# A two-layer transformer on one core: a deeper software pipeline in the first layer, three query projections behind row tiles, and a new place for one unit's keys

## What was changed

In the first layer the list `order` puts three tiles of kind 1 ahead instead of two, and tiles of kind 2 one step later; VectorE normalises up to four tiles ahead; the first row statistics come in two parts; GpSimd adds the biases two tiles ahead; the last two transposes of kind 2 stand behind the first twelve products of the hidden layer; the unpacking of the first hidden weight moves one tile forward, that of the first down weight (`unpack2(0, 0, True)`) behind the last low parts. In the attention the last three projections (`LATE = 3`) run in twelve pieces behind the first twelve row tiles, where unread products stood; the remaining row tiles carry two unread products each, where the last five carried one. ScalarE takes these three projections between its sign and absolute-value passes, and GpSimd starts the next queries without waiting for all projections. Unit 1's keys are loaded once, into their place KS[:, 1], without waiting for the projections; KN, its ones and the later load of group 1 are gone. Lines that only renumber `rstd` are left out.

```diff
         order = [(1, 0), (1, 1)]
-        for t in range(TT):
-            if t >= 1:
-                order.append((2, t - 1))
-            if t + 2 < TT:
-                order.append((1, t + 2))
-        order.append((2, TT - 1))
+        order.append((1, 2))
+        for t in range(TT + 2):
+            if t >= 2:
+                order.append((2, t - 2))
+            if t + 3 < TT:
+                order.append((1, t + 3))
...
+        LATE = 3
...
-            sp.wait_ge(sem("proj_done"), len(PROJ))
-            load_group(KN, 1, "kn_loaded")
-            load_ones(KN)
+            load_group(KS[:, 1], 1, "kn_loaded")
...
-                if U < 4:
+                if U < 3:
                     keys((U + 6) % KVH)
...
                 pool.tensor_tensor(W0L[:, k], W0[:, k], f32(W0H[:, k]), ALU.subtract).then_inc(sem("w0l_done"), 1)
-            rstd(slice(2, TT), 2)
+                if k == 1:
+                    rstd(slice(2, QT), 2)
+            rstd(slice(QT, TT), 3)
...
-            for t in range(TT):
-                if t == TT - 1:
-                    low13(0, 0)
+            def bias0(t):
 
                 pool.wait_ge(sem("xn_done"), seq[(1, t)] + 1)
                 pool.tensor_tensor(X[:, t], X[:, t], BIAS0[:], ALU.add).then_inc(sem("bias_done"), 1)
-                rstd(slice(t, t + 1), 3 + t)
+
+            bias0(0)
+            bias0(1)
+            for t in range(TT):
+                rstd(slice(t, t + 1), 4 + t)
+                if t + 2 < TT:
+                    pool.wait_ge(sem("xn_done"), seq[(2, t)] + 1)
+                    bias0(t + 2)
+                if t == TT - 3:
+                    low13(0, 0)
...
-            pool.wait_ge(sem("ys_done"), len(PROJ))
+            pool.wait_ge(sem("ys_done"), PROJ.index(("q", 0, 1)) + 1)
             next_q(1)
...
+            high(seq[(1, 2)])
             for t in range(TT):
-                if t >= 1:
-                    high(seq[(2, t - 1)])
-                if t + 2 < TT:
-                    high(seq[(1, t + 2)])
+                if t >= 2:
+                    high(seq[(2, t - 2)])
+                if t + 3 < TT:
+                    high(seq[(1, t + 3)])
...
-                if t == TT - 2:
+                if t == TT - 3:
                     w_high(0, 0, True)
+            high(seq[(2, TT - 2)])
+            high(seq[(2, TT - 1)])
             w_high(1, 1, True)
-            high(seq[(2, TT - 1)])
...
-                while taken < len(PROJ) and taken < (3, 4, 5, 8, 12)[u]:
+                while taken < len(PROJ) and taken < min((3, 4, 5, 8, 12)[u], len(PROJ) - LATE):
...
             act.activation(RAWO[:], RAWO[:], ACT.Abs).then_inc(sem("abso_done"), 1)
+            take(9)
             act.wait_ge(sem("wf_loaded"), 16)
             act.activation(SGF[:], RAWF[:], ACT.Sign).then_inc(sem("sgf_done"), 1)
+            take(10)
+            take(11)
...
-            stats(2, TT)
+            stats(2, QT)
+            stats(QT, TT)
+            normalise(seq[(1, 2)], 2, 2)
+            normalise(seq[(1, 3)], 3, 2)
+            low(seq[(1, 2)])
             for t in range(TT):
-                if t + 2 < TT:
-                    normalise(seq[(1, t + 2)], t + 2, 2)
+                if 1 <= t < TT - 1:
+                    normalise(seq[(2, t - 1)], t - 1, 4 + t - 1)
                 dve.wait_ge(sem("y0_done"), t + 1)
                 dve.wait_ge(sem("bias_done"), t + 1)
                 dve.tensor_tensor(X[:, t], PS[:, 2 + t % 2], X[:, t], ALU.add).then_inc(sem("resid_done"), 1)
                 residual_stats(t, t)
-                if t >= 1:
-                    low(seq[(2, t - 1)])
-                if t + 2 < TT:
-                    low(seq[(1, t + 2)])
-                normalise(seq[(2, t)], t, 3 + t)
-                if t == TT - 3:
+                if t >= 2:
+                    low(seq[(2, t - 2)])
+                if t + 3 < TT:
+                    low(seq[(1, t + 3)])
+                if t + 4 < TT:
+                    normalise(seq[(1, t + 4)], t + 4, 3)
+                if t == TT - 4:
                     unpack13(0, 0, True)
+            for t in range(TT - 2, TT):
+                normalise(seq[(2, t)], t, 4 + t)
             unpack13(1, 1, False)
+            for t in range(TT - 2, TT):
+                low(seq[(2, t)])
             unpack2(0, 0, True)
-            low(seq[(2, TT - 1)])
...
                 ins.then_inc(sem("y0_done"), 1)
-                if t >= 1:
-                    transpose(seq[(2, t - 1)])
-                if t + 2 < TT:
-                    transpose(seq[(1, t + 2)])
+                if t == 0:
+                    transpose(seq[(1, 2)])
+                if t >= 2:
+                    transpose(seq[(2, t - 2)])
+                if t + 3 < TT:
+                    transpose(seq[(1, t + 3)])
...
                             if n == 0 and w == 1:
+                                transpose(seq[(2, TT - 2)])
                                 transpose(seq[(2, TT - 1)])
...
-                    for u in range(3, len(PROJ) - 1):
+                    for u in range(3, len(PROJ) - LATE):
                         project(u)
...
-                if n == 0:
-                    pe.wait_ge(sem("ys_done"), len(PROJ) - 2)
-                if n < KT:
-                    project(len(PROJ) - 1, (n,))
+                if n < LATE * KT:
+                    project(len(PROJ) - LATE + n // KT, (n % KT,))
                 elif n < MAXT + AHEAD - 3:
-                    busy(2 if n < MAXT else 1)
+                    if n == LATE * KT:
+                        pe.wait_ge(sem("ys_done"), len(PROJ) - 2)
+                    busy(2)
```

More of the change, by code:

```diff
@@ L164, in build @@
         KF = rp("KF", [P, TOK], F32R)
-        rp = Region(xnl_at + 3 * TOK * 4)
-        KN = rp("KN", [P, TOK], F32R)
-        assert rp.at <= xn_at
         rp = Region(xnh_at)
@@ L543, in _ @@
             for t in range(TT):
-                rstd(slice(t, t + 1), 3 + TT + t)
+                rstd(slice(t, t + 1), 4 + TT + t)
             def rest(u, y, dst):
@@ L629, in _ @@
             scaled_output()
+            pool.wait_ge(sem("ys_done"), len(PROJ))
             def two_units(i):
@@ L639, in _ @@
             pool.wait_ge(sem("kn_loaded"), KS_SEM)
-            pool.wait_ge(sem("ks_loaded"), KVH * KS_SEM)
+            pool.wait_ge(sem("ks_loaded"), (KVH - 1) * KS_SEM)
             pool.memset(CS[:], 0.0).then_inc(sem("cs_zero"), 1)
@@ L660, in norm4 @@
             def norm4(t):
-                rstd(slice(t, t + 1), 3 + 2 * TT + t)
+                rstd(slice(t, t + 1), 4 + 2 * TT + t)
                 if t >= QT:
-                    pool.wait_ge(sem("rstd_done"), 3 + 2 * TT + t)
+                    pool.wait_ge(sem("rstd_done"), 4 + 2 * TT + t)
                     pool.tensor_scalar(NMR[:, t:t + 1], MV[:, t, 0:1], RSTD[:, t:t + 1], -1.0, ALU.mult,
@@ L1165, in _ @@
                         dve.tensor_scalar(MV[:, t, 1:2], MV[:, t, 1:2], EPS, None, ALU.add).then_inc(sem("mv_done"), 1)
-                        dve.wait_ge(sem("rstd_done"), 3 + TT + t)
+                        dve.wait_ge(sem("rstd_done"), 4 + TT + t)
                         n = t
@@ L1288, in normal_x @@
             def normal_x(t):
-                dve.wait_ge(sem("rstd_done"), 3 + 2 * TT + t)
+                dve.wait_ge(sem("rstd_done"), 4 + 2 * TT + t)
                 if t >= 2:
@@ L1590, in keys @@
             def keys(U, g):
-                return (KF, KN)[U] if isinstance(U, int) and U < 2 else KS[:, g]
+                return KF if isinstance(U, int) and U < 1 else KS[:, g]
             def score_rows(n, slot, g, i, c, first):
@@ L1792, in rows @@
                                 elif U in (2, 4, 6):
-                                    pe.wait_ge(sem("ks_loaded"), (U + 2) * KS_SEM)
+                                    pe.wait_ge(sem("ks_loaded"), min(U + 2, KVH - 1) * KS_SEM)
                             score_rows(U * MAXT + MAXT + i, V & (RING - 1), V & (KVH - 1), i % MAXT, c, False)
@@ L1830, in _ @@
                     pe.wait_ge(sem("mt_done"), 1)
-                    pe.wait_ge(sem("ks_ones"), 16 * LANES * 3)
+                    pe.wait_ge(sem("ks_ones"), 16 * LANES * 2)
+                    pe.wait_ge(sem("ys_done"), len(PROJ))
                     for j in range(REP):
@@ L1838, in _ @@
                     score_rows(n, n // MAXT, n // MAXT, n % MAXT, c, n < 2)
-                if n == 0:
-                    pe.wait_ge(sem("ys_done"), len(PROJ) - 2)
-                if n < KT:
-                    project(len(PROJ) - 1, (n,))
+                if n < LATE * KT:
+                    project(len(PROJ) - LATE + n // KT, (n % KT,))
                 elif n < MAXT + AHEAD - 3:
-                    busy(2 if n < MAXT else 1)
+                    if n == LATE * KT:
+                        pe.wait_ge(sem("ys_done"), len(PROJ) - 2)
+                    busy(2)
                 if n == MAXT + 1:
-                    pe.wait_ge(sem("ys_done"), len(PROJ))
```

(2 more changed lines are left out.)

## The computation

```python
def reference(x, ...):
    x = x + linear(_layernorm(x), weight * block_mask) + bias          # 512 x 512, 32 x 32 blocks on or off
    n = _layernorm(x)
    x = x + (silu(n @ W1.T) * (n @ W3.T)) @ W2.T                       # hidden 1376, W unpacked from 4 bits
    n = _layernorm(x)                                                  # 32 query heads, 8 key heads of 16
    q, k, v = (nan_to_num(n @ sign(w).T * scale) for w in (q_weight, k_weight, v_weight))
    x = x + nan_to_num((softmax(q @ k.T / 4) @ v) @ sign(o_weight).T * o_scale)
    routing = softmax(x @ gate_w.T)                                    # 8 experts
    return x + (x * (routing @ in_scale)) @ sign(weight).T * (routing @ out_scale) + bias
```

## The kernel as it stood

| | |
|---|---|
| median of three runs | 700.82 us (699.92 to 701.67) |
| the profiled execution | 699.92 us, its span 698.1 us, mean granted clock 0.975 |
| busy share of the span | TensorE 95%, VectorE 83%, ScalarE 56%, GpSimd 30% |
| 20 to 30 us | TensorE busy 8.11 of 10.00 us, VectorE 7.94, granted clock 0.83 |
| 30 to 50 us | TensorE busy 20.00 of 20.00 us, VectorE 19.55, granted clock 1.00 |
| 50 to 60 us | TensorE busy 6.28 of 10.00 us, VectorE 9.80, granted clock 0.93 |
| 60 to 70 us | TensorE busy 9.44 of 10.00 us, VectorE 9.73, granted clock 0.73 |
| 280 to 300 us | TensorE busy 20.00 of 20.00 us, VectorE 19.00, granted clock 1.00 |

### Profiler output for the unedited kernel

How to read it: one execution, slowest core, us unless ns; L and a number is a source line. 1 busy time by engine, 2 the same in 40 slices (tenths; PEclk the granted TensorE clock), 3 DMA queues, 4 the chain that set the end, 5 groups by cost and what they waited for, 6 DMA issues and landing times.

```text
span 698.1 us, 12101 instructions
## 1 busy us (share of the span) xinstructions
PE 665.3 (95%) x4449; PEld 390.0 (56%) x4449; DVE 577.6 (83%) x778; ACT 392.8 (56%) x729; POOL 209.2 (30%) x211
## 2 busy tenths in 40 slices
PE   2897999999999999999999999999999999999996
PEld 1785888787888887443333333333333333345775
DVE  6899777715776788978999999999999999784786
ACT  2342232201322133347888888889888888767352
POOL 2444323102230112610304142050413203064496
PEclk9998999999999999979999999999999999999898
DMA  8711634302300033411122121201112110000012
GB/s 305 176 31 46 169 93 118 104 1 65 87 1 0 1 99 88 134 46 40 40 58 70 32 49 28 51 10 34 47 33 49 26 47 11 9 25 9 1 45 77
DMA packets 24510, 41.13 MB, mean 59 GB/s; under 512 B 8176, under 2 KB 9776, under 8 KB 23944
## 3 DMA queue, kind: packets, MB, share of 16 engines
q1 hardware_dynamic: 24456, 40.40, 21.4%
HBM read 25.42 MB, written 2.22 MB: 40 GB/s over the span
## 4 chain that ended last, share of the span: by engine, by line
PE 75%; DVE 12%; issue 5%; ACT 4%; POOL 2%; DMA 1%; DVEq 0%; POOLq 0%; ACTq 0%
PE PS L1619 22%; PE PS L1634 20%; PE PS L1463 6%; PE PS L1465 6%; PE PS L1464 6%; PE PS L1600 4%; PE PS L1570 3%; DVE sb_XN L1034 2%; PE PS L1647 2%; ACT sb_PR L913 2%; PE PS L1588 1%; PE PS L1745 1%; DVE sb_N L1079 1%; DVE sb_HF L1132 1%; DVE sb_UU L1126 1%
## 5 line engine op out<-in xcount | busy, mean ns | idle before, releaser
L1212 DVE TENSOR_REDUCE sb_MX<-PS 128x1 f32<-128x1024 f32 x256 | 305.3, 1219 | 17.9 <-PE PS L1600 14.2
L913 ACT ACTIVATE sb_PR<-PS 128x512 f32<-128x512 f32 x512 | 275.9, 600 | 52.8 <-PE PS L1619 33.4
L1600 PE MATMUL PS<-sb_KS,sb_QS 48*128 48x512 f32 x448 | 167.3, 448 | 0.0
L1634 PE MATMUL PS<-sb_PR,sb_VS 128*32 128x256 f32 (+1 forms) x1856 | 160.0, 417 | 0.1
L1619 PE MATMUL PS<-sb_QS,sb_KS 50*128 50x512 f32 x448 | 158.0, 445 | 1.1 <-ACT sb_PR L913 0.7
L1619 PEld LDWEIGHTS PS<-sb_QS,sb_KS 50*128 50x128 f32 x448 | 66.2, 184 | 90.8 <-ACT sb_PR L913 69.8
L1634 PEld LDWEIGHTS PS<-sb_PR,sb_VS 128*32 128x32 f32 x1856 | 36.7, 108 | 78.7 <-issue 51.2
L1463 PE MATMUL PS<-sb_XNH,sb_WH 128*128 128x512 f32 x176 | 69.9, 397 | 1.4 <-DVE sb_X L1158 0.9
L1464 PE MATMUL PS<-sb_XNL,sb_WH 128*128 128x512 f32 x176 | 69.4, 395 | 0.0
L1465 PE MATMUL PS<-sb_XNH,sb_WL 128*128 128x512 f32 x176 | 69.3, 394 | 0.0
L1600 PEld LDWEIGHTS PS<-sb_KS,sb_QS 48*128 48x128 f32 x448 | 67.5, 184 | 3.2 <-DVE sb_MX L1212 3.0
(11 more groups left out here) (201 smaller groups left out, 995.2 us busy)
## 6 DMA issues: line engine op xcount, KB each, us to landing
sb_QS<-sb_QP SPq DMA_DIRECT2D x96, 64.0 KB, 2.3
sb_P<-in_p SPq DMA_DIRECT2D x22, 256.0 KB, 2.8
sb_S<-in_s SPq DMA_DIRECT2D x22, 256.0 KB, 4.1
sb_KS<-sb_KP SPq DMA_DIRECT2D x48, 64.0 KB, 2.5
sb_S<-in_s SPq DMA_DIRECT2D x44, 64.0 KB, 2.4
sb_X<-in_x SPq DMA_DIRECT2D x4, 512.0 KB, 9.0
sb_NUM<-sb_OT SPq DMA_DIRECT2D x60, 32.0 KB
sb_DEN<-inv SPq DMA_DIRECT2D x7, 256.0 KB
```

The costliest lines, as they stand in the source:

```text
L913: act.activation(PR[:, s % 2, j], PS[:, key_bank(key_turn(U, s, j))], ACT.Exp, scale=float(HD) ** -0.5).then_inc(sem("exp_done"), 1)
L1212: dve.tensor_reduce(MX[:, par, i % LANES, i // LANES:i // LANES + 1], PS[:, b:b + 2], mybir.AxisListType.XY, ALU.max).then_inc(sem("max_do ...
L1600: ins = pe.matmul(PS[:, b + c], QS[at:at + SROWS, slot, j, P * qt:P * qt + P], keys(n // MAXT if isinstance(n, int) else None, g)[at:at + ...
L1634: ins = pe.matmul(PS[at:at + 32, 6, qs], VS[:, par, s], PR[:, s % 2, j, qs], start=(s == 0 and b == 0), stop=(s == TT - 1 and b == blocks ...
```

## Expected

TensorE and VectorE were taken to share the first layer's limit, with gains only at its two ends. Net gains of 5.5 us there and 1.2 us in the attention's opening sum to 6.7 us: about 694.0 us, range 690.5 to 697.5 us.

## On the chip

Slower: a run takes 2.7% more time than it did.

The changed kernel takes 718.66 us (median of four runs, 718.35 to 721.39) against 700.40 us (median of four runs of the kernel before): a ratio of 1.0266, with a 95% interval of 1.0237 to 1.0296. It is 18.3 us slower, where 6.7 us less had been forecast. The profiled execution took 718.9 us with a span of 717.1 us, and its mean granted clock is 0.942 where it was 0.975.

A forecast was written before the change was run, and what follows sets the result against it.

The forecast's parts named there:

- The late projections: Attention's opening: two projections more leave the path; gain capped at 2.40 us, VectorE's idle time before its first row maximum.
- The attention's part: Attention's opening: the 2.40 us cap less 1.2 us for more unread products, a net gain of 1.2 us.
- Five later row tiles with one unread product more: Attention: two unread products instead of one in five later row tiles cost at most 2.5 us, half counted, 1.2 us.
- The first two layers: First layer and start of hidden layer: shorter TensorE waits and less clock loss, minus a give-back; net gain 5.5 us.
- The three waits named: First layer: TensorE waits of 1.89, 3.72 and 0.56 us for normalised tiles, 6.2 us, should mostly go.
- the 2.7 us counted: Between 60 and 70 us: some 2.7 us lost at the granted clock of 0.73 should go with the waits.
- The give-back named: First hidden products wait for low weights, and tiles 6 and 7 are normalised after VectorE's backlog; 3.4 us lost.
- The strongest way to the other side: First hidden block: delayed VectorE keeps TensorE waiting, clock low longer, unread products cost 2.5 us; some 703 us; slower 0.05.
- The new place of unit 1's keys: Key loads in the attention: it only takes loads away, off the path; no gain counted.

## Looking back

### Why the prediction was wrong

The main cause of the 18.3 us is a wait of 3.26 us on TensorE ahead of the first row tile, and the low granted clock behind it. The change takes two projections from in front of the row tiles, and TensorE then stands still until the keys of unit 0 have landed. Behind this wait the granted clock was 0.50, that is 1.2 GHz, and it stayed there from about 269 to 337 us. A row tile cost 2.30 us instead of 1.32 us, and the way from the first row tile to the loop over units 49.7 us instead of 27.6 us. Two runs show that it is the wait: with sixteen unread products in its place and nothing else changed the kernel took 695.75 us instead of 718.66 us, and the kernel before, with nothing but a later load of these keys, waited 2.84 us and took 726.38 us (one run) instead of 700.41 us.

Point by point:

- **The late projections were to gain 2.40 us, VectorE's idle time ahead of its first row maximum: the step that failed.** The cap was sought on the one engine that was seen idle. What came next on TensorE's own way was not asked: its first row product also waits for the keys' loads, and these landed shortly before the projections ended. In the kernel before, the SyncE queue had issued the keys' last load at 271.17 us, the median of these loads was 2.5 us from issue to landing, and TensorE's first row tile started at 273.95 us without a recorded wait: little room was left. With the projections put back, and the rest of the change kept, the first row tile started at 268.19 us against 268.02 us in the changed kernel; with the late projections alone, on the old first layer, at 273.09 us against 273.95 us. The term was 2.40 us; measured, it is 0.2 to 0.9 us. The attention's part, forecast as a gain of 1.2 us, cost 23.8 us: 718.66 us with it, 694.82 us with the projections put back.
- **The clock was left out of that term.** The prediction counted the clock in the first layer, where the granted clock had been 0.73, but not where it was to make TensorE idle. The Trainium skill's page "TensorE: Matmul & The Clock Gate", in its part on the HAM clock gate, knows two states of the clock, half and full rate, throttled by default and released by activity. The trace agrees on the two levels: 0.50 and 1.00. On the release the trace shows less: through the row tiles TensorE was recorded busy for 10.00 of 10.00 us, and the clock did not rise in them; it stayed at 0.50 for some 68 us. Here the measurement decides: the price of the wait was 20.9 us in the row tiles (49.7 us, against 28.8 us with the wait filled) and 2.6 us behind them (19.6 against 17.0 us to the fourth weighing of values).
- **Five later row tiles with one unread product more were to cost 1.2 us: right in size.** At full clock, with the wait filled, the way from the first row tile to the loop over units was 28.8 us (270.21 to 299.00 us), and with the projections and unread products put back 27.6 us (268.19 to 295.80 us): 1.2 us. The prediction had halved its bound of 2.5 us without a row for the half; that it fits is partly luck.
- **The first two layers were to gain 5.5 us net: right in size, 5.6 us, by luck, since the steps under it were not.** The three waits named, 6.2 us, went; three others came, 0.43 and 0.28 us for low parts of the first weight and 1.08 us for a normalised tile, so 4.4 us of waits were saved. The clock gave more than the 2.7 us counted: from the first transposes to the second token half of the hidden layer TensorE was busy for 43.75 us instead of 48.98 us with the same work, at a mean granted clock of 1.00 instead of 0.91. The give-back named, 3.4 us for the first low weights and for tiles 6 and 7, did not come: the first hidden products started at 52.92 us without a recorded wait, and the last two transposes at 55.89 us. So TensorE was 9.65 us ahead at the second token half of the hidden layer. It lost 4.0 us of that later, 3.0 us of it in four waits for low parts of weights of 0.6 to 0.8 us each, because VectorE and ScalarE set the pace there: VectorE's first step on each block of hidden rows came every 12.0 us in both kernels, and the first of all at 68.55 us instead of 74.18 us, 5.63 us earlier. What counted was when VectorE was through with the work it had queued ahead of this step, and not TensorE's waits.
- **The strongest way to the other side was put in the wrong place.** It named a longer wait at the first hidden block, 703 us. The loss came in the attention.
- **The new place of unit 1's keys** showed no cost: in the run that keeps it and the deeper first layer, but not the late projections, the kernel took 694.82 us, 5.6 us less than before, which is what the first two layers gain. It was not run by itself.

What stays open is why the row tiles hold a clock of 1.00 where TensorE worked up to them without a wait, and do not raise it from 0.50, while the loop over units did raise it in every run. From what length of wait the loss begins was not tried either: ahead of the row tiles no run had a wait shorter than 2.68 us. Elsewhere shorter ones were followed by a low clock as well: in the kernel before, waits of 0.45 and 1.07 us at the start of the loop over units by 0.50 from 305 to 313 us. The wait of 1.08 us in the changed kernel's first layer was not followed by one: the clock stayed at 1.00 from 20 to 30 us. So these rows give no one length from which the loss begins.

### What to carry to other kernels

Before work is taken from in front of a point, list everything that point waits for, with the time at which each is ready, and not only the engine that is seen idle; a load that ends together with the removed work has hidden behind it, and leaves next to nothing to gain (here 0.2 to 0.9 us). Ask then what TensorE does in the time set free: here standing still for about 3 us was followed by over 20 us of loss at the low clock, and sixteen products that nobody reads, put into that time, were worth 22.9 us. But even with the wait filled the late projections gained nothing: 695.75 us, against 694.82 us without them. If a stretch at low clock is suspected, read the granted clock and the count of instructions, since the busy time was full at either level here (10.00 of 10.00 us, with 18 instructions at 0.50 and 31 at 1.00).

### What was not expected of the hardware

A wait of under 3 us on TensorE (2.84 us, with nothing of its own program changed) was followed by a granted clock of 0.50 for some 68 us (from about 278 to 346 us, in every stretch from 280 to 340 us), while TensorE was recorded as busy all the time but for two short waits (0.9 and 0.3 us). In this run the clock fell only behind the wait, within the second row tile; where a wait of 2.68 us stood there, the first pair of row products was slow already (1.19 us). The same stream of row tiles ran at 1.00 throughout where TensorE had worked up to it without a wait: in the kernel before, with the wait filled, and with the projections put back. On the queue, the issue of a 64 KB load between tiles took SyncE 0.62 to 0.65 us (3.71 and 3.87 us for six), so that twelve in a row took 7.7 us, three times the 2.5 us from issue to landing of one.
